# Query bias by matrix product, mask in the normalisation, and a re-ordered sync queue and drain in a two-layer attention and expert kernel

## Chip, cores and metric

One core of one Trainium2 chip. The metric is the device time of one execution in microseconds, the median of the runs shown.

## What is computed

The state `x` is [8, 256, 128] in float32; `ctx` is [8, 64, 128]. Four residual steps follow each other, each on the layer-normalised state:

```python
x = x + L0_xattn(layernorm(x), ctx)           # 16 heads of 8, out @ Wp + bp
x = x + L0_ffn(layernorm(x))                  # 16 experts, top 2 by logits, relu, hidden 256
x = x + L1_xattn(layernorm(x), ctx, masks)    # q = x @ Wq.T + bq, k with bk, v with bv, masked softmax
x = x + L1_ffn(layernorm(x))                  # 8 experts, top 2, capacity 256, gelu, hidden 512
```

The second attention masks keys by a mask per batch and by a mask per query row.

## The kernel before

The work is cut by batch: 8 batches of 256 rows, two tiles of 128 rows each. There are five stages.

1. *First attention.* A software pipeline of rounds, one batch a round. In round i, TensorE makes the scores of batch i+1 (`scores`, four quarters), the transposed scores of batch i (`scores_T`, four quarters), the query product of batch i+2 (`q_product`), the values and their transposes of batch i, and the routing of batches i-1 and i-2 (`router`, `ranks`). Each engine has its own list: `order(L)` for TensorE and for ScalarE, `iteration` and `second_iteration` for VectorE. The query is split into three bfloat16 parts: high on ScalarE (`q_high`), the rest on VectorE (`rest_query`), middle on ScalarE (`q_middle`), low on VectorE (`low_query`). The sync queue then copies the parts into `qst` by six transfers a batch (`q_rows`, L434), which `scores` waits for. GpSimd scatters the normalised rows into the experts' bins in DRAM.
2. *First experts.* 62 blocks of 128 rows, two halves of 31. TensorE turns a block (L817), multiplies by the first weights (L827) and the second (L836); VectorE adds the bias (`result`, L1533) and copies weights; the sync queue loads blocks eight ahead (`load_block`) and writes results (`keep_results`, L483). Between the blocks, at fixed steps s, lie leftovers of the first attention, the table of the second half, the second layer's keys and values (`second_k`, `second_v`), its masks (`live_keys`, `live_queries`) and the start of the second attention.
3. *Second attention.* As the first, with `order(1)` and `second_iteration`. Its query product is followed by `bias_query` on VectorE (L1172), which adds `bq` and multiplies with the mask of live queries into `qf`; `q_high` waits for that. GpSimd gathers the first experts' results (L1937), VectorE adds them (`add_rows`; for batches 6 and 7 ScalarE scales them and VectorE adds in `add_scaled`, L1076), and GpSimd scatters rows by slot (`send_second`, L1926). A batch's scatter waits for its slots (`slots`, L1203), for ScalarE's `shares`, and, in GpSimd's order, for the rows of the next batch (`second_copy`).
4. *Drain.* The rounds after the last query: scores and then values stop, routing goes on. `last_counts` closes it, then 36 products of no use keep TensorE's clock (`warm_up`, L888).
5. *Second experts and sum.* Eight windows of 256 rows, then results are scattered, loaded and added.

In the first attention the sync queue's list is `steps(0, [(q_rows, 2), (later, None), (weight_pairs, None)])`: in round i the query of batch i+2, then `later` (inputs of the second layer; the clears of the bins, 512 KB a command, in rounds 1, 4 and 5), then `weight_pairs`, where each pair of experts is four commands and a pad fill of 138 KB (`fill`, L394):

```python
for b in ((), (), (0, 1), (2,), (3,), (4, 5), (6,), (7,))[i]:
    ffn_weights(L, b)
    fill(L, b)
```

TensorE's list of a round of the second attention:

```python
return [(scores_T, 0, 0), (scores, 1, 0), (xn_transpose, 2), (scores_T, 0, 1), (scores, 1, 1), (q_product, 2),
        (scores, 1, 2), (scores_T, 0, 2), (warm_rows, None), (scores_T, 0, 3), (scores, 1, 3), (ranks, -2),
        (max_transpose, 1), (values, 0), (xl_transpose, -1), (o_transpose, 0), (router, -1)]
```

Each engine works through its list in order, so a wait holds everything behind it on that engine. The reciprocal of the sums (`inverse_sums`, L1096) is the first VectorE operation of a round and is used below to mark its start.

Of the kernel before, what the change touches and what calls it, by code (L numbers as in the profile page):

```python
# [56 lines left out]
def tensors(nc, ctx):  # L57
# [30 lines left out]
    m.bq = sb("bq", [P, 1])  # L88
# [39 lines left out]
    m.qf = sb("qf", [P, 2, S])  # L128
# [65 lines left out]
def mixture_kernel(nc, a, out):  # L194
    with ExitStack() as ctx:
# [50 lines left out]
        sem.qf_ok = ctx.enter_context(nc.semaphore("qf_ok"))  # L246
# [121 lines left out]
        def _(sp):  # L368
# [68 lines left out]
            load_x(2)  # L437

            def later(L, i):
# [4 lines left out]
                if i == 1:  # L444
                    clear(0, 0)
                    clear(0, 1)
                    for dst, src in ((wk[1][:], a["L1_xattn_Wk"]), (wv[1][:], a["L1_xattn_Wv"]), (m.bk[:], a["L1_xattn_bk"])):
                        sp.dma_start(dst, src).then_inc(sem.in_l1, 16)
                if i == 2:
                    for dst, src in ((m.bv[:], a["L1_xattn_bv"].partition_broadcast(P)), (m.bq[:], a["L1_xattn_bq"]),  # L450
# [36 lines left out]
            for J in range(NB0):  # L487
# [4 lines left out]
                if J in (2, 6, 10, 14):  # L492
                    empty_rows(J // 4)
                if J == 19:
# [40 lines left out]
        def _(pe):  # L535
# [57 lines left out]

            def block_rows(h):
# [16 lines left out]
            def q_product(L, b):  # L611
# [5 lines left out]
                read["PJ"] = (sem.qf_ok, b + 1) if L else (sem.qr_ok, n + 1)  # L617
                mm(PJ[:, 0:S], wq[L][:], m.xnT[:, n % 2, :]).then_inc(sem.q_ps, 1)  # L618
# [171 lines left out]
            def order(L):  # L790
                if L == 0:
# [5 lines left out]
                        (scores, 1, 2), (scores_T, 0, 2), (warm_rows, None), (scores_T, 0, 3), (scores, 1, 3), (ranks, -2),  # L797
# [45 lines left out]
            for s in range(NB0 + 2):  # L843
# [32 lines left out]
                if s == 24:  # L876
                    block_rows(1)
                if s in (48, 54):
# [7 lines left out]
            steps(1, order(1), first=0)  # L886
            last_counts()
            warm_up(PA[0], 36)  # L888
# [41 lines left out]
        def _(dve):  # L930
# [63 lines left out]
            def live_queries(g):  # L994
# [3 lines left out]
                   ALU.min).then_inc(sem.live_ok, 1)  # L998

# [168 lines left out]
            def bias_query(b):  # L1168
                n = B + b
                dve.wait_ge(sem.q_ps, n + 1)  # L1170
                dve.wait_ge(sem.live_ok, 4)
                stt(m.qf[:, n % 2, :], PJ[:, 0:S], m.bq[:, 0:1], m.live[:, b, :], ALU.add, ALU.mult).then_inc(sem.qf_ok, 1)  # L1172

            def rest_query(L, b):
                n = B * L + b
                dve.wait_ge(sem.qh_ok, n + 1)
                tt(m.qr[:, n % 2, :], m.qf[:, n % 2, :] if L else PJ[:, 0:S], m.qh[:, n % 2, :], ALU.subtract).then_inc(sem.qr_ok, 1)
# [74 lines left out]

            def shifts(L, b):
# [825 lines left out]
```

## Time and profile before

| what | value |
|---|---|
| median of 3 runs | 338.3 us (338.09 to 339.64) |
| the profiled execution | 337.33 us, its span 335.5 us |
| mean granted TensorE clock | 0.944 of full |
| busy: PE, DVE, ACT, POOL | 263.2, 231.8, 181.2, 146.5 us |
| chain that ended last, by engine | PE 42%, DVE 23%, DMA 10%, issue 10%, SPq 4%, ACT 4%, POOL 3% |
| DMA | 46.24 MB, mean 138 GB/s |

PE is TensorE, PEld its weight loads, DVE VectorE, ACT ScalarE, POOL GpSimd, SPq the sync engine's queue of DMA commands. In a timeline a row is: start, duration of the row's instructions together, engine, line, operation, output <- inputs with shapes, count, and in brackets the idle time before it with what ended it. Durations of neighbouring rows overlap, since instructions are pipelined; the pitch is the distance of two starts. In the chain, a piece ends where the next one starts.

### The profile page before, as it was taken

How to read it: one execution, taken by the hardware profiler on the slowest of the kernel's cores; microseconds unless marked ns; L12 is line 12 of the kernel's file. 1: busy time of each engine (PE TensorE's matmuls, PEld its weight loads, DVE VectorE, ACT ScalarE, POOL GpSimd, SP SyncE). 2: the span in 40 equal slices, each digit the busy share in tenths (PEclk: the TensorE clock that was granted, in tenths of full speed). 3: DMA queues.
4: the chain of work that ended last, by engine and by line, in shares of the span. 5: the costliest groups of instructions: out<-in, count | busy, mean ns of one | idle time of the engine just before them, and what ended most of it. 6: DMA issues, size and time to landing. Idle time of an engine off the chain costs nothing.

```text
span 335.5 us, 7726 instructions
## 1 busy us (share of the span) xinstructions
PE 263.2 (78%) x2153; PEld 198.1 (59%) x2169; DVE 231.8 (69%) x945; ACT 181.2 (54%) x515; POOL 146.5 (44%) x176
## 2 busy tenths in 40 slices
PE   6567899699778989798999777888888468999500
PEld 2435566455558788687989555565655234899500
DVE  7878798678876677577777759999887721234324
ACT  2476767465456746556788465777655220745100
POOL 7260005523463712426870067555555772154600
PEclk9879999989999999999999999999999959999955
DMA  8332466757984555926555326544454114111157
GB/s 197 84 73 78 126 181 187 215 149 199 274 255 140 172 174 152 189 67 157 156 145 142 105 70 212 135 130 140 139 154 144 52 53 110 52 39 42 32 156 235
DMA packets 66906, 46.24 MB, mean 138 GB/s; under 512 B 8624, under 2 KB 62256, under 8 KB 66864
## 3 DMA queue, kind: packets, MB, share of 16 engines
q1 hardware_dynamic: 62048, 37.37, 40.3%
q0 software_dynamic: 3680, 7.71, 8.0%
q10 hardware_dynamic: 1136, 0.66, 0.9%
q8 instruction: 19, 0.31, 0.4%
q14 instruction: 23, 0.19, 0.2%
HBM read 22.01 MB, written 15.84 MB: 113 GB/s over the span
## 4 chain that ended last, share of the span: by engine, by line
PE 42%; DVE 23%; DMA 10%; issue 10%; SPq 4%; ACT 4%; POOL 3%; DVEq 1%; ACTq 1%; POOLq 0%
PE ps L836 7%; PE ps L827 6%; DVE mx L1032 6%; PE ps L904 4%; PE ps L913 4%; DMA qst<-ql 4%; SPq L434 3%; DMA w<-ys 2%; PE ps L618 2%; PE ps L690 2%; PE ps L698 2%; PE ps L817 2%; PE ps L637 2%; PE ps L675 1%; DMA xb<-xs 1%
## 5 line engine op out<-in xcount | busy, mean ns | idle before, releaser
L1901 POOL DMA_INDIRECT xs<-xl,slot x32 | 31.6, 987 | 43.6 <-DVE slot L1203 35.7
L1937 POOL DMA_INDIRECT hT<-ys,yrow x32 | 34.9, 1091 | 34.2 <-issue 27.0
L1032 DVE TENSOR_REDUCE mx<-ps 128x8 bf16<-128x512 f32 x64 | 43.1, 684 | 9.3 <-PE ps L637 9.0
L1829 ACT ACTIVATE oT<-ps,b 128x128 f32<-128x128 f32 x124 | 38.8, 365 | 15.5 <-PE ps L827 13.2
L1738 ACT ACTIVATE pT<-ps 128x512 f32<-128x512 f32 x64 | 37.7, 592 | 15.0 <-PE ps L676 14.1
L836 PE MATMUL ps<-w,oT 128*128 x248 | 40.9, 287 | 1.4 <-ACT oT L1829 0.6
L827 PE MATMUL ps<-xbT,w1b 128*128 128x128 f32 x248 | 38.4, 277 | 1.0 <-DVE yb L1533 0.7
L1926 POOL DMA_INDIRECT xs<-xl,slot x32 | 32.0, 1002 | 13.4 <-issue 7.9
L836 PEld LDWEIGHTS ps<-w,oT 128*128 128x128 f32 x248 | 32.5, 191 | 6.2 <-issue 5.7
L827 PEld LDWEIGHTS ps<-xbT,w1b 128*128 128x128 f32 x248 | 32.8, 192 | 2.4 <-ACT xbT L1673 1.6
L1673 ACT ACTIVATE xbT<-ps 128x128 f32<-128x128 f32 (+1 forms) x70 | 20.1, 288 | 22.8 <-PE ps L817 11.3
L676 PE MATMUL ps<-qst,kst 128*128 128x256 bf16 x128 | 32.0, 277 | 0.0
L637 PE MATMUL ps<-kst,qst 128*128 128x128 bf16 x256 | 24.5, 220 | 7.7 <-DMA qst<-ql 4.4
L1533 DVE TENSOR_TENSOR yb<-ps,b 128x128 f32<-128x128 f32 x62 | 17.9, 288 | 18.1 <-PE ps L836 17.6
L2021 POOL DMA_INDIRECT ys<-yb,xb x16 | 15.6, 977 | 24.9 <-DVE yb L1652 22.2
L637 PEld LDWEIGHTS ps<-kst,qst 128*128 128x128 bf16 x256 | 18.7, 100 | 12.1 <-issue 4.8
L1525 DVE COPY w1b<-w 128x256 f32 x62 | 19.0, 307 | 5.4 <-PE ps L827 3.0
L1882 ACT ACTIVATE hT<-ps,b 128x256 f32<-128x256 f32 x32 | 14.2, 474 | 11.7 <-PE ps L904 11.7
L690 PE MATMUL ps<-pT,vb 128*32 128x256 f32 x256 | 17.2, 384 | 1.5 <-ACT pT L1738 1.4
L817 PE MATMUL ps<-ident,xb 128*128 128x128 f32 x62 | 17.1, 278 | 1.4 <-DMA xb<-xs 1.4
L541 PE MATMUL ps<-onesb 128*128 128x512 bf16 x54 | 17.1, 487 | 1.1 <-DVE onesb L940 1.1
L1992 POOL TENSOR_TENSOR x<-x,bp 128x256 f32<-128x256 f32 x8 | 6.4, 796 | 24.7 <-DMA xs<-hT 24.5
(241 smaller groups left out, 616.7 us busy)
## 6 DMA issues: line engine op xcount, KB each, us to landing
w<-in_L_ffn_W SPq DMA_DIRECT2D x24, 256.0 KB
xb<-xs SPq DMA_DIRECT2D x62, 64.0 KB, 2.9
ys<-yb SPq DMA_DIRECT2D x14, 256.0 KB, 2.8
qst<-qh SPq DMA_DIRECT2D x45, 64.0 KB, 2.6
xs<-hT SPq DMA_DIRECT2D x4, 512.0 KB, 4.4
w<-in_L_ffn_W SPq DMA_DIRECT2D x16, 128.0 KB
ys<-hT SPq DMA_DIRECT2D x4, 512.0 KB, 3.6
w<-ys SPq DMA_DIRECT2D x8, 256.0 KB, 7.1
```

Source lines behind the costliest of these rows:

```text
L637: i = mm(o[:, c * P:(c + 1) * P], m.qst[:, n % 3, 4 * g + c, t * P:(t + 1) * P], m.kst[:, b, 4 * g + c, :, :], start=(L == 0), stop=True, ...
L676: i = mm(o, m.kst[:, b, 2 * u + c, :, :], m.qst[:, n % 3, 2 * u + c, :], start=False, stop=True, skip_group_check=True)
L690: i = mm(PO[r:r + 32, (c // 4) * S:(c // 4 + 1) * S], vb[L][:, b, c, :], m.pT[:, c, :])
L817: pe.transpose(PA[J % 2][:, 0:P], m.xb[:, J % U, 0:D], m.ident[:]).then_inc(sem.bx_ps, 1)
L827: i = mm(to_bank(J)[:, g * P:(g + 1) * P], m.w1b[:, J % 4, g * P:(g + 1) * P], m.xbT[:, J % 2, 0:P])
L836: i = mm(to_bank(J)[:, F0:F0 + D], m.h0[:, J % 2, g * P:(g + 1) * P], m.w2_0[:, g, bass.ds(e * D, D)], start=(g == 0), stop=(g == 1))
L1032: dve.tensor_reduce(m.mx[:, n % 2, u // 2, 8 * (u % 2):8 * (u % 2) + 8], PA[u % 2][:].rearrange("p (h k) -> p h k", h=8), AX.X, ALU.max).t ...
L1738: fn(m.pT[:, 2 * u:2 * u + 2, :].rearrange("p c q -> p (c q)"), PT_[u % 2][:], ACT.Exp, scale=SCALE).then_inc(sem.pT_ok, 1)
L1829: i = fn(m.h0[:, J % 2, g * P:(g + 1) * P], [PT_[0], PT_[1], PO][J % 3][:, g * P:(g + 1) * P], ACT.Relu, bias=m.b1_0[:, bass.ds(e, 1), g])
L1901: pool.indirect_dma_start(xs0[b // SPLIT], bass.IndirectOffsetOnAxis(ap=m.slot[:, 2 * b + t, k:k + 1], axis=0), m.xl[:, b % XLB, 0, t, 0:D ...
L1926: pool.indirect_dma_start(xs1, bass.IndirectOffsetOnAxis(ap=m.slot[:, 2 * b + t, k:k + 1], axis=0), xl[:, k, t, :], None, bounds_check=E1N ...
L1937: pool.indirect_dma_start(m.yl[:, b % 4, k, t, :], None, ys0[b // SPLIT], bass.IndirectOffsetOnAxis(ap=m.yrow[:, 2 * b + t, k:k + 1], axis=0),
```

## The change

- *Query bias.* `bias_query` and `qf` go. The bias is loaded as one row, split once into three bfloat16 parts (`query_bias`, VectorE, step 24 of the first experts), and added by three products with one partition, bias part times the row of live queries, onto the query product in PSUM. `q_high` and `rest_query` of the second layer read PSUM.
- *Mask.* The factor of live queries is now in the normalisation: `live_columns` makes a column of it by 16 products of one column (TensorE, step 34) and a minimum (VectorE, step 38); `live_scale` multiplies the inverse deviation by it, ahead of `shifts`; ScalarE's `normal` uses the product `rl`.
- *Sync queue.* The clears of the first half are issued in the setup, behind `load_x(2)` and ahead of batch 2's query. Weight pairs: one in round 1 and one in round 2. The eight pad fills move to blocks 16 to 23 of the first experts.
- *Ranks.* On TensorE `ranks` moves from behind the fourth scores to behind the third transposed scores. On VectorE `own_ranks` comes before the fourth maximum, `rank_sums` and `slots` right behind it.
- *Drain.* Once there are no scores to make, `residual` and the moments come ahead of `largest` and `chosen` on VectorE. On TensorE the first two transposed scores of batch 7 come ahead of the transposes and the router of the round before. The warm-up has 26 products.

```diff
-            def fill(L, b):
-                if b == 0:
-                    sp.wait_ge(sem.in_place, 16 * 4)
+            def fill(b):
...
             q_rows(0, 1)
             load_x(2)
+            clear(0, 0)
+            clear(0, 1)
...
                 if i == 1:
-                    clear(0, 0)
-                    clear(0, 1)
...
-                for b in ((), (), (0, 1), (2,), (3,), (4, 5), (6,), (7,))[i]:
+                for b in ((), (0,), (1,), (2,), (3,), (4, 5), (6,), (7,))[i]:
                     ffn_weights(L, b)
-                    fill(L, b)
...
+                if J == 16:
+                    sp.wait_ge(sem.in_place, 16 * 4)
+                if 16 <= J < 16 + E1N:
+                    fill(J - 16)
...
+            def live_columns():
+                after_read("PM")
+                read["PM"] = (sem.lc_ok, 1)
+                for t in range(NT):
+                    i = mm(PM[:, t:t + 1], m.keep[:, t // QT, t % QT * P:(t % QT + 1) * P], m.onesb[0:S2, 0:1])
+                i.then_inc(sem.lc_ps, 1)
...
-                read["PJ"] = (sem.qf_ok, b + 1) if L else (sem.qr_ok, n + 1)
-                mm(PJ[:, 0:S], wq[L][:], m.xnT[:, n % 2, :]).then_inc(sem.q_ps, 1)
+                read["PJ"] = (sem.qr_ok, n + 1)
+                if n == B:
+                    pe.wait_ge(sem.bq_ok, 1)
+                i = mm(PJ[:, 0:S], wq[L][:], m.xnT[:, n % 2, :], start=True, stop=(L == 0), skip_group_check=True)
+                if L == 1:
+                    for part in range(3):
+                        i = mm(PJ[:, 0:S], m.bqs[:, part, :], m.live[0:1, b, :], start=False, stop=(part == 2), skip_group_check=True)
+                i.then_inc(sem.q_ps, 1)
...
-                        (scores, 1, 2), (scores_T, 0, 2), (warm_rows, None), (scores_T, 0, 3), (scores, 1, 3), (ranks, -2),
+                        (scores, 1, 2), (scores_T, 0, 2), (ranks, -2), (warm_rows, None), (scores_T, 0, 3), (scores, 1, 3),
...
-            steps(1, order(1), first=0)
+            steps(1, order(1), first=0, end=B - 2)
+            steps(1, order(1)[:-3], first=B - 2, end=B - 1)
+            scores_T(1, B - 1, 0)
+            scores_T(1, B - 1, 1)
+            xl_transpose(1, B - 3)
+            o_transpose(1, B - 2)
+            router(1, B - 3)
+            steps(1, order(1)[4:5] + order(1)[7:], first=B - 1, end=B)
+            steps(1, order(1), first=B)
             last_counts()
-            warm_up(PA[0], 36)
+            warm_up(PA[0], 26)
...
+            def query_bias():
+                bh, bm, bl = (m.bqs[:, part, :] for part in range(3))
+                then(copy(bh, m.bqf[:]))
+                then(tt(m.bqf[:], m.bqf[:], bh, ALU.subtract))
+                then(copy(bm, m.bqf[:]))
+                then(tt(m.bqf[:], m.bqf[:], bm, ALU.subtract))
+                copy(bl, m.bqf[:]).then_inc(sem.bq_ok, 1)
...
-            def bias_query(b):
...
+            def live_scale(b):
+                p = b % 2
+                at["scale"] = mark(tt(m.rl[:, p, :], m.rs[:, 0, p, :], m.lc[:, b, :], ALU.mult))
...
+                if on(add) and not on(scored):
+                    residual(1, add)
+                    add_moments(1, add)
                 if on(done_):
                     largest(1, done_)
-                if on(add):
+                if on(add) and on(scored):
                     residual(1, add)
+                if on(add) and not on(scored):
+                    add_mean(1, add)
...
-                if on(query):
-                    bias_query(query)
...
+                if on(done_):
+                    own_ranks(1, done_)
                 if on(scored):
                     maximum(1, scored, 3)
                 if on(done_):
-                    own_ranks(1, done_)
+                    rank_sums(1, done_)
+                if on(done_):
+                    slots(1, done_)
                 if i <= B:
                     newton(1, i)
+                if on(fresh):
+                    live_scale(fresh)
...
-                if on(done_):
-                    rank_sums(1, done_)
...
-                if on(done_):
-                    slots(1, done_)
```

## Rows read from the trace of the kernel before

**Rows 1.** Timeline of VectorE, first attention: the reciprocal of each round

```profile
52.20 0.36 DVE L1096 RECIPROCAL rec<-ps 128x32 f32<-128x32 f32 x1
...
61.52 0.35 DVE L1096 RECIPROCAL rec<-ps 128x32 f32<-128x32 f32 x1
...
73.88 0.36 DVE L1096 RECIPROCAL rec<-ps 128x32 f32<-128x32 f32 x1 [0.24 <-PE ps L698]
```

**Rows 2.** Timeline of the sync queue: query parts of batches 2 and 5

```profile
29.16 1.83 SPq L434 DMA_DIRECT2D qst<-qh  x3
...
57.73 1.84 SPq L434 DMA_DIRECT2D qst<-qh  x3
```

**Rows 3.** Timeline of TensorE and ScalarE around batch 5's query, first attention

```profile
55.01 0.70 PE L618 MATMUL ps<-xnT,wq 128*128 128x256 f32 x2
...
55.74 0.38 ACT L1673 ACTIVATE qh<-ps 128x256 bf16<-128x256 f32 x1
...
64.70 0.38 PE L637 MATMUL ps<-kst,qst 128*128 128x128 bf16 x4 [2.17 <-DMA qst<-ql]
...
66.52 1.12 PE L618 MATMUL ps<-xnT,wq 128*128 128x256 f32 x2
```

**Rows 4.** Chain of waits, in order of time: start us, us, what

```profile
32.31 2.39 DMA qst<-ql
...
60.90 3.55 DMA qst<-ql
...
227.63 0.18 DVE t L1230
...
232.03 0.11 PE ps L675
```

**Rows 5.** Timeline of TensorE and VectorE, a round of the second attention

```profile
228.37 0.60 DVE L1241 TENSOR_SCALAR xl<-x,mv,rs 128x128 f32<-128x128 f32 x2
...
230.28 0.33 DVE L1096 RECIPROCAL rec<-ps 128x32 f32<-128x32 f32 x1
...
231.42 0.38 PE L637 MATMUL ps<-kst,qst 128*128 128x128 bf16 x4 [0.34 <-issue]
...
233.43 0.48 DVE L1172 SCALAR_TENSOR_TENSOR qf<-ps,bq,live 128x256 f32<-128x256 f32 x1
...
235.40 0.39 PE L637 MATMUL ps<-kst,qst 128*128 128x128 bf16 x4
235.63 0.17 PE L765 MATMUL ps<-oh,upper 128*128 128x8 bf16 x1
...
235.81 0.17 PE L768 MATMUL ps<-s,minus 128*128 128x8 bf16 x1
...
235.83 0.69 DVE L1032 TENSOR_REDUCE mx<-ps 128x8 bf16<-128x512 f32 x1
...
239.41 0.36 DVE L1096 RECIPROCAL rec<-ps 128x32 f32<-128x32 f32 x1 [1.14 <-PE ps L698]
```

**Rows 6.** Stretch of the rounds: length; busy PE, PEld, DVE, ACT, POOL; clock; DMA

```profile
203.50:248.40 44.90, 37.13 (x374) 26.64 (x377) 41.15 (x169) 30.95 (x83) 25.30 (x35) 1.00 0.51 143
```

**Rows 7.** Timeline of VectorE, TensorE and GpSimd, drain

```profile
256.97 0.36 DVE L1096 RECIPROCAL rec<-ps 128x32 f32<-128x32 f32 x1 [1.08 <-PE ps L698]
...
259.40 0.13 DVE L1166 TENSOR_TENSOR s<-s,oh 128x16 bf16<-128x16 bf16 x1
...
260.72 1.07 PE L690 MATMUL ps<-pT,vb 128*32 128x256 f32 x16 [0.70 <-ACT pT L1738]
...
263.52 0.99 POOL L1926 DMA_INDIRECT xs<-xl,slot  x1 [1.06 <-issue]
...
272.47 10.41 PE L541 MATMUL ps<-onesb 128*128 128x512 bf16 x36
...
277.94 0.97 POOL L1926 DMA_INDIRECT xs<-xl,slot  x1 [0.30 <-issue]
```

**Rows 8.** Waits of the sync queue: who waited for whom, total us, times, longest

```profile
SPq L483 <- DVE yb L1533: 28.9, 13, 3.7
```

More of the change, by code:

```diff
@@ L87, in tensors @@
     m.bp = sb("bp", [P, P])
-    m.bq = sb("bq", [P, 1])
+    m.bqf = sb("bqf", [1, P])
+    m.bqs = sb("bqs", [1, 3, P], BF16)
+    m.lc = sb("lc", [P, B, QT])
+    m.rl = sb("rl", [P, 2, QT])
     m.bk = sb("bk", [P, 1])
@@ L127, in tensors @@
     m.xnT = sb("xnT", [P, 2, S])
-    m.qf = sb("qf", [P, 2, S])
     m.qr = sb("qr", [P, 2, S])
@@ L877, in _ @@
                     block_rows(1)
+                if s == 34:
+                    live_columns()
                 if s in (48, 54):
@@ L998, in live_queries, with live_columns @@
                    ALU.min).then_inc(sem.live_ok, 1)
+            def live_columns():
+                dve.wait_ge(sem.lc_ps, 1)
+                ts(m.lc[:], PM[:, 0:NT].rearrange("p (b t) -> p b t", b=B), 1.0, None, ALU.min).then_inc(sem.lc_ok, 1)
+                dve.wait_ge(sem.lc_ok, 1)
+            def query_bias():
[5 more added lines that the diff above has]
+                copy(bl, m.bqf[:]).then_inc(sem.bq_ok, 1)
             def mask_rows(g):
@@ L1251, in second_rows @@
                 j.then_inc(sem.pair_ok, 1)
+            def live_scale(b):
+                p = b % 2
+                at["scale"] = mark(tt(m.rl[:, p, :], m.rs[:, 0, p, :], m.lc[:, b, :], ALU.mult))
             def shifts(L, b):
                 p = (B * L + b) % 2
-                stt(m.shift[:, p, :], m.mv[:, 0, p, :, 0], -1.0, m.rs[:, 0, p, :], ALU.mult, ALU.mult).then_inc(sem.norm_ok, 1)
+                if L:
+                    need(at["scale"])
+                stt(m.shift[:, p, :], m.mv[:, 0, p, :, 0], -1.0, m.rl[:, p, :] if L else m.rs[:, 0, p, :], ALU.mult,
+                    ALU.mult).then_inc(sem.norm_ok, 1)
             def iteration(L, i):
@@ L1342, in second_iteration @@
                     maximum(1, scored, 0)
-                if on(add):
+                if on(add) and on(scored):
                     add_moments(1, add)
@@ L1346, in second_iteration @@
                     tally(1, done_)
-                if on(add):
+                if on(add) and on(scored):
                     add_mean(1, add)
-                if on(query):
-                    bias_query(query)
                 if on(done_):
@@ L1610, in _ @@
                     second_keys((s - 34) // 2)
+                if s == 24:
+                    query_bias()
+                if s == 38:
+                    live_columns()
                 if s in (33, 35, 37, 39):
@@ L1622, in _ @@
                     newton(1, (s - 46) // 6 - 3)
+                    live_scale((s - 46) // 6)
                     shifts(1, (s - 46) // 6)
-                if s in (51, 57):
-                    bias_query((s - 51) // 6)
                 if s in (53, 59):
@@ L1690, in normal @@
                 for t in range(QT):
-                    i = fn(m.xn[:, n % 2, t, :], m.x[:, 2 * b + t, :], ACT.Identity, scale=m.rs[:, 0, n % 2, t:t + 1],
+                    i = fn(m.xn[:, n % 2, t, :], m.x[:, 2 * b + t, :], ACT.Identity,
+                           scale=m.rl[:, n % 2, t:t + 1] if L else m.rs[:, 0, n % 2, t:t + 1],
                            bias=m.shift[:, n % 2, t:t + 1])
```

18 lines of the change are left out of this document (8 added, 10 removed).

## The prediction

> **What bounds the kernel now.** I read the busy time by stage, then the chain of waits, then the engine timelines where the chain runs. Four stretches matter.
>
> *First attention.* Reciprocals come once a round. Two of them are 12.36 us apart (61.52 to 73.88), the two before 9.32 [rows 1]. Why: the high part of batch 5's query is worked out on ScalarE at 55.74 and out at 56.12, but the sync queue takes it up only at 57.73, behind two weight pairs and two pad fills [rows 2, 3]. Its last part goes out at 60.90 and needs 3.55 us to land, so TensorE stands 2.17 us, and then runs at the lower clock: a query product takes 1.12 us, 0.70 before the stand [rows 3, 4].
>
> *First experts.* Two products after another with hardly a stand: what TensorE is given there is added to the time, but for one spot each where it waits for VectorE's table and for a block load.
>
> *Second attention, rounds.* From batch 3's reciprocal at 230.28 to batch 4's at 239.41 are 9.13 us [rows 5]. VectorE is busy 41.15 of 44.9 us [rows 6], which speaks for taking work off it. But TensorE issues without a gap from 231.42 to the fourth scores, which end at 235.40 + 0.39 = 235.79, and VectorE's fourth maximum starts at 235.83 [rows 5]. So TensorE sets that maximum, with VectorE right behind it.
>
> *Drain.* GpSimd scatters almost without rest from 263.52 to its last scatter at 277.94. It could not start earlier, as ScalarE's shares for batch 5 stand behind the sums of batch 7, and these behind the last value product, at 260.72 [rows 7].
>
> **The change, part by part** (a gain is negative).
>
> *Clears and weights.* In round 2 the sync queue issues one weight pair instead of two, and no fill. Batch 5's query is then taken up when it is ready, at 56.17 instead of 57.73: 1.56 earlier. Landing: 2.39 is a light row, 3.55 is today's [rows 4]; I take 2.9, as half the traffic is left: 0.65 more. Both together take the 2.17 us stand away, and with it the lower clock behind it. So the round comes down to its neighbour's length: 12.36 - 9.32 = -3.04. I add 0.2 for the next round, whose query lands sooner too. Ends: -1.56 (landing and clock stay) and -4.0 (the round after gains as much as the landing, 1.0, on top). The two clears move in front of batch 2's query in the same queue. They are two commands of 0.61 each (1.84 for three [rows 2]) in a pause that ends at 29.16 [rows 2]; without that pause they would cost 1.2. Sum: -3.2.
> [...]
>
> *Expert stage.* The query products of batches 0 and 1 get three one-partition products of 256 columns each. No row has one partition: from below, the 8-column rank products follow each other by 0.026 (235.63 to 235.81 for eight [rows 5]), from above, a 256-column product takes 0.11 [rows 4]. I take 0.11, as the column count is theirs: 2 x 0.33 = 0.66; the low end is 0.16. The skill sides with the upper end: in "TensorE: Matmul & The Clock Gate", section "LDWEIGHTS", a load goes by its columns and not by the contraction, so that one partition saves nothing. `query_bias` is five small operations, each waiting for the one before, at 0.18 and more a step [rows 4]: 0.9, in the blocks where VectorE works out the second half's table and TensorE needs it; ends 0 and 1.1. The mask's scale puts one such step, 0.2, before a shift on the chain. The two removed `bias_query` lay beside TensorE's work: 0. The eight fills, 0.6 each, are covered by the queue's 28.9 us of waits for expert results [rows 8]; if one block load comes late behind them, it costs about 1. `live_columns`, 16 products of one column, 0.4 us, stands before a block load that TensorE waits for: 0. Sum: 0.66 + 0.9 + 0.2 = +1.8.
>
> *Rounds.* VectorE loses the biased query, 0.48 [rows 5], and gets 0.1 for the scale. But 0.33 (bias products) and 0.21 (eight rank products) now stand before the fourth scores on TensorE: the fourth maximum starts 0.54 later. Behind it, rank sums and slots, about 0.3, now precede the variance and the rows out, and the own ranks, 0.09, no longer do; with 0.1 for the scale the rows come 0.33 later. In a round that also adds scaled rows, the next reciprocal hangs on these rows (228.37, then 230.28 [rows 5]): 0.54 + 0.33 = 0.87. In one that does not, it hangs on the maxima's transpose, the values and their transpose: 0.54 less 0.05 for the own ranks, 0.49. The five rounds with a query: the first hangs on the gather: 0. The second adds scaled rows, but starts with a query's landing, which comes 0.8 earlier, since ScalarE takes the query from PSUM without waiting for VectorE: 0.1. The third: 0.87. The fourth and fifth: 0.98. Sum: +2.0. Ends: -1.5 (VectorE is the bound, each round -0.3) and +3.0.
>
> *Drain.* Two moves work against each other. Two transposed scores of batch 7 now precede the transposes of batches 5 and 6, which brings the last value product forward, but batch 6's reciprocal 0.7 back. And batch 5's rank products now stand in front of batch 7's fourth transposed scores. They wait for the running counts: today 2.43 after batch 6's reciprocal (256.97 to 259.40 [rows 7]), in the new order 2.9, as the moments come first. So counts at 257.66 + 2.9 = 260.56, ranks 260.85, fourth transposed scores to 261.65, ScalarE's weights 0.6, last value product at 262.3 instead of 260.72: +1.6. GpSimd's run starts as much later. Batch 6's scatters wait for batch 7's rows too, and these come 5.3 after their reciprocal instead of 4.4 (slots and the wait for ranks are ahead of them). Sum: +1.7. Ends: -0.75 (the ranks never wait) and +2.5.
> Ten of the 36 warm-up products go. They end at 272.47 + 10.41 = 282.88 [rows 7] and cover only waiting for the experts' rows: 0, and see rival 3.
>
> **Sum:** -3.2 + 1.8 + 2.0 + 1.7 = +2.3. The profiled execution took 337.33 us (span 335.5), 0.97 under the median of 338.3. So 339.6 on its base and **340.6** on the median's, which I predict; own range 338.8 to 342.5.
>
> **Rivals.**
> 1. *Faster: TensorE's order does not bind.* The place is the fourth maximum. If it starts when VectorE is ready, each of five rounds gains 0.3 (-1.5), and in the drain the ranks find their counts ready (-0.75); with -3.2, and +0.9 in the experts (the products and the scale, the table hidden), -4.5: 333.8. For it: VectorE busy nine tenths. Against: TensorE's gapless run up to 0.04 us before that maximum. It decides once TensorE has over 0.54 us of slack before the fourth scores. 0.22.
> 2. *Halves cancel.* The rounds as forecast, but the ranks do not hold up the last value product: -3.2 + 1.8 + 2.0 - 0.75 = -0.15: 338.2. For it: the counts need be only 1.6 earlier. 0.23.
> 3. *Worse: the clock.* With 26 products TensorE may stand some 2 us before the experts. The 2.17 us stand was followed by products at the lower clock [rows 3]; each query product lost 0.42 there (1.12 against 0.70), and four products of that size at the start of the experts would lose 1.7: 342.3. Against: the warm-ups themselves run partly at the lower clock, 0.29 each on the mean (10.41 / 36), so 26 last long. The section "HAM oscillation" of the page on TensorE warns of such stands before dense work; the row of 1.12 agrees that they cost. 0.10.
> 4. *The first stage gives its issuing only,* -1.6 for -3.2: 342.2. 0.05.
> The forecast has 0.40.
>
> **Numbers.** A measurement of this kernel tells about 0.5%, 1.7 us, from no change. Slower: 0.30 of the forecast's 0.40, rivals 3 and 4: 0.45. Same: its other 0.10 and 0.21 of rival 2: 0.31. Faster: rival 1 and the rest of rival 2: 0.24. The range for 8 in 10 takes in rivals 2 to 4, their errors, and the near half of rival 1: 334.8 to 343.3.
>
> **What the profile after would show.** Right: the 12.36 us round at 9.3 to 9.8 and the 2.17 us stand gone; the third to fifth round of the second attention at 9.6 to 10.0, VectorE idle before the fourth maximum; in the drain TensorE idle before a rank product that waits for the counts, the fourth transposed scores behind it. Wrong: rounds of 9.0 or less; a last value product within 3.8 us of batch 6's reciprocal; a first stage that ends less than 1.6 or more than 4 us earlier.

## The result and the profile after

The changed kernel took 345.62 us in the median of four executions (343.75 to 347.61), the kernel before beside it 338.96: ratio 1.0199, 95% interval 1.0133 to 1.0265. Measured again at the end it was 345.92 us, 1.0206 (1.0160 to 1.0252). The profiled execution took 345.21 us, span 343.4, 7.9 more than before. The forecast was 340.6, with 343.3 as the upper end: the right side, a third of the size. Medians take all executions; ratios and intervals leave out those over 1.5% above the fastest of their kernel.

Two executions of this kernel differ by more than many of its parts cost, so a stretch is compared over all profiles. VectorE's 16 reciprocals cut each profile into stretches. "Setup" is the first reciprocal's time, "att. 1" reciprocals 1 to 8, "r4" the fourth gap in it, "experts" 8 to 10 (with the first round of the second attention), "r2-5" 10 to 14, "drain" 14 to 16, "tail" from there to the end, all in us.

| profile | setup | att. 1 | r4 | experts | r2-5 | drain | tail |
|---|---|---|---|---|---|---|---|
| before | 33.79 | 67.63 | 12.36 | 110.46 | 36.50 | 14.82 | 72.30 |
| after | 35.09 | 67.03 | 9.44 | 112.13 | 38.43 | 17.05 | 73.67 |
| e1 queue part | 34.13 | 65.70 | 9.79 | 110.35 | 37.24 | 14.81 | 72.37 |
| e2 bias | 33.92 | 66.61 | 11.77 | 111.25 | 37.03 | 14.82 | 71.97 |
| e3 ranks, drain, 26 | 34.55 | 69.95 | 13.41 | 111.08 | 37.61 | 17.47 | 73.84 |
| e4 after, 36 | 35.73 | 65.41 | 9.44 | 113.33 | 39.58 | 17.89 | 72.36 |
| e5 ranks | 34.27 | 67.58 | 12.00 | 110.68 | 37.34 | 15.40 | 72.13 |
| e6 drain order | 35.01 | 67.38 | 11.47 | 111.05 | 36.76 | 15.40 | 72.60 |
| e7 after, 36, last ranks late | 35.59 | 65.34 | 9.43 | 113.48 | 38.47 | 16.47 | 72.85 |
| e8 queue part, quiet | 36.05 | 65.48 | 9.43 | 111.58 | 36.70 | 14.80 | 70.89 |
| e9 queue part, fills back | 34.41 | 65.78 | 9.80 | 109.56 | 37.24 | 14.80 | 71.91 |
| e10 fills only | 36.63 | 66.37 | 10.46 | 112.65 | 36.71 | 14.81 | 71.83 |
| e11 queue part, fills early | 36.06 | 65.25 | 9.44 | 109.97 | 37.01 | 14.81 | 72.00 |
| e12 as e7, fills early | 34.53 | 66.35 | 10.46 | 111.90 | 38.06 | 15.53 | 72.83 |
| e13 after again | 34.41 | 65.75 | 9.80 | 112.10 | 38.29 | 16.96 | 74.19 |
| e14 after, fills back | 34.11 | 65.25 | 9.43 | 112.89 | 38.18 | 17.05 | 74.12 |
| e15 e9 and bias | 35.90 | 65.72 | 10.48 | 110.95 | 36.96 | 14.82 | 71.95 |
| e16 e15 and drain order | 34.37 | 65.81 | 9.82 | 110.77 | 37.05 | 15.40 | 72.90 |
| e17 before, 26 | 35.46 | 69.47 | 11.82 | 112.36 | 36.84 | 14.81 | 73.66 |
| e18 weights only | 36.58 | 67.11 | 9.79 | 111.55 | 36.17 | 14.81 | 71.58 |

*First attention.* The sync queue of the kernel after, in the round whose query came late [rows 2]:

```profile
52.92 1.45 SPq L392 DMA_DIRECT2D w<-in_L_ffn_W  x3
54.41 0.47 SPq L392 DMA_DIRECT2D b<-in_L_ffn_b  x1
57.65 2.18 SPq L436 DMA_DIRECT2D qst<-qh  x3
59.88 1.32 SPq L436 DMA_DIRECT2D qst<-qm  x2
61.25 0.60 SPq L436 DMA_DIRECT2D qst<-ql  x1
```

After one weight pair the queue is free at 54.88 and takes up the query at 57.65, just after ScalarE has it. TensorE's stand of 2.17 us [rows 3] is gone, and this gap between reciprocals is 9.44 us. But the stage ends 0.70 later than before (eighth reciprocal at 102.12 for 101.42): the setup is 1.3 longer, the third gap 0.6 (9.93 for 9.32) and the sixth 1.4. VectorE of before, then VectorE and GpSimd of after, show operations behind the first two:

```profile
17.12 2.49 DVE L957 TENSOR_SCALAR kst<-krep,hmask 96x2048 bf16<-96x2048 bf16 x2
```

```profile
17.02 4.27 DVE L986 TENSOR_SCALAR kst<-krep,hmask 96x2048 bf16<-96x2048 bf16 x2
57.63 0.71 DVE L1207 TENSOR_TENSOR s<-four,s 128x16 bf16<-128x16 f32 x1
...
17.17 1.82 POOL L2046 TENSOR_TENSOR x<-x,bp 128x256 f32<-128x256 f32 x2
18.94 1.79 POOL L2024 MEMSET vb<- 128x2048 f32 x1
57.54 0.76 POOL L2046 TENSOR_TENSOR x<-x,bp 128x256 f32<-128x256 f32 x1
```

Of the two masked-keys operations of after the first took 0.72 us and the second 3.63; it ends at 21.29, after GpSimd's clear ends at 20.73. The sum at 57.63 takes 0.71 (0.18 before) and ends when GpSimd's addition, begun 0.09 earlier, does. In the sixth gap (11.37 for 10.00) it is the clock; a stretch, its length, each engine's busy time, then PEclk, DMA share and GB/s:

```profile
89.50:92.50 3.00, 2.55 (x19) 1.18 (x20) 1.57 (x11) 0.87 (x3) 0.99 (x1) 0.51 1.04 331
```

PEclk is 0.51, the 1.2 GHz level; the same work before ran at 1.00, 2.4 GHz. Behind a stand of 0.90 us, 13 value products take 1.91 us; before, behind one of 0.74, they took 1.03.

The clears in front of batch 2's query show in other profiles. The sync queue and TensorE of e1, the queue's part alone:

```profile
29.50 2.56 SPq L432 DMA_DIRECT2D qst<-qh  x3
...
36.02 0.61 PE L638 MATMUL ps<-kst,qst 128*128 128x128 bf16 x8 [1.49 <-DMA qst<-ql]
```

Before, these three commands took 1.83 us [rows 2] and TensorE stood 0.76. In five of the twelve profiles with the clears early (e1, e9, e12, e13, e16) TensorE stands 1.49 to 1.55 us here and the first gap is 10.55 to 10.61; in the other seven, and in all eight without them, the stand is 0.76 to 0.95 and the gap 9.82 to 10.02.

*Experts.* The sync queue among the blocks, first a row of before, then of after (padrow is a fill), and TensorE of after:

```profile
137.44 1.64 SPq L476 DMA_DIRECT2D xb<-xs  x3
```

```profile
139.73 0.41 SPq L477 DMA_DIRECT2D xb<-xs  x1
140.19 0.45 SPq L396 DMA_DIRECT2D xs<-padrow  x1
140.82 0.35 SPq L477 DMA_DIRECT2D xb<-xs  x1
141.22 0.45 SPq L396 DMA_DIRECT2D xs<-padrow  x1
141.86 0.34 SPq L477 DMA_DIRECT2D xb<-xs  x1
142.24 0.98 SPq L396 DMA_DIRECT2D xs<-padrow  x2
143.26 0.45 SPq L484 DMA_DIRECT2D ys<-yb  x1
...
143.52 0.30 PE L836 MATMUL ps<-ident,xb 128*128 128x128 f32 x1 [1.29 <-DMA xb<-xs]
```

TensorE turns the blocks in the order of their loads. Counted so, the block that it stands for at 143.52 is the 29th, loaded at 139.73; before, the same load went out at 137.44, the first of three, and TensorE did not wait for it. Of the 2.29 us, 0.54 are the stage's later start (its transposes near 118 us); four fills of 0.43 to 0.46 us, issued between 130.50 and 135.0, are 1.8.

*Second attention, fourth round of five with a query*, TensorE and VectorE of after, against [rows 5]:

```profile
236.52 0.49 PE L636 MATMUL ps<-live,bqs 1*128 1x256 bf16 x3
236.94 0.39 PE L653 MATMUL ps<-sel,mb 128*128 128x512 bf16 x1
237.83 0.17 PE L784 MATMUL ps<-oh,upper 128*128 128x8 bf16 x1
239.33 0.39 PE L656 MATMUL ps<-kst,qst 128*128 128x128 bf16 x4
...
238.96 0.43 DVE L1222 TENSOR_TENSOR ql<-qr,qm 128x256 bf16<-128x256 f32 x1 [0.48 <-ACT qm L1726]
239.76 0.69 DVE L1076 TENSOR_REDUCE mx<-ps 128x8 bf16<-128x512 f32 x1 [0.27 <-PE ps L656]
```

The three bias products occupy TensorE for 0.42 us (236.52 to 236.94). The fourth maximum comes 6.25 us after the reciprocal at 233.51, 0.70 later than before (5.55) where 0.54 was forecast, and VectorE waits 0.27 for it, as well as 0.48 for ScalarE's middle part, which used to be hidden behind the biased query.

*Drain and second experts*, TensorE of after, against [rows 7]:

```profile
262.62 0.27 PE L695 MATMUL ps<-qst,kst 128*128 128x256 bf16 x1
264.97 0.17 PE L784 MATMUL ps<-oh,upper 128*128 128x8 bf16 x1 [2.08 <-DVE s L1210]
265.17 0.27 PE L694 MATMUL ps<-mb,sel 128*128 128x256 bf16 x1
266.46 1.42 PE L709 MATMUL ps<-pT,vb 128*32 128x256 f32 x16 [0.69 <-ACT pT L1792]
268.57 1.12 PE L717 MATMUL ps<-ident,oT 128*128 128x128 f32 x4
...
280.02 7.78 PE L546 MATMUL ps<-onesb 128*128 128x512 bf16 x26
290.50 0.41 PE L925 MATMUL ps<-ident,xb 128*128 128x128 f32 x2 [2.70 <-DMA xb<-xs]
291.38 3.44 PE L933 MATMUL ps<-xbT,w 128*128 128x256 f32 x8 [0.47 <-ACT xbT L1726]
```

The rank products wait 2.08 us for the counts, the last batch's fourth transposed scores stand behind them, and the last value product starts 4.67 us after batch 6's reciprocal (261.79), not 3.75. It then runs partly at the lower clock: 1.42 us (1.07 before), the transposes 1.12 (0.66). The 26 warm-ups end at 287.80, TensorE stands 2.70 us, and the experts' first eight products take 3.44 us where before they took 1.99. The granted clock from 291.38 to 294.80 is 0.57; in the same work before it was 1.00.

### The profile page after: what moved, and what is told of

It reads as the page before. It is cut to its first block, busy times and chain, and to the rows that moved or that the text cites. A ratio compares the mean times of both kernels' runs of the same rounds, so it can differ in the third digit from the quotient of the medians.

```text
span 343.4 us, 7783 instructions
## 1 busy us (share of the span) xinstructions
PE 269.8 (79%) x2183; PEld 201.0 (59%) x2199; DVE 234.4 (68%) x951; ACT 181.5 (53%) x515; POOL 145.3 (42%) x176
## 4 chain that ended last, share of the span: by engine, by line
PE 47%; DVE 22%; issue 9%; DMA 9%; SPq 5%; ACT 4%; POOL 2%; ACTq 1%; DVEq 1%; POOLq 0%
PE ps L855 7%; PE ps L846 6%; DVE mx L1076 5%; PE ps L933 5%; PE ps L942 4%; PE ps L656 3%; PE ps L694 2%; PE ps L695 2%; DMA ys<-yb 2%; DMA w<-ys 2%; SPq L436 2%; PE ps L709 2%; PE ps L717 2%; PE ps L633 2%; PE ps L836 2%
## 5 line engine op out<-in xcount | busy, mean ns | idle before, releaser
L1955 POOL DMA_INDIRECT xs<-xl,slot x32 | 31.5, 985 | 59.9 <-DVE slot L1241 52.0
L1883 ACT ACTIVATE oT<-ps,b 128x128 f32<-128x128 f32 x124 | 38.7, 363 | 15.3 <-PE ps L846 13.4
L1980 POOL DMA_INDIRECT xs<-xl,slot x32 | 31.4, 980 | 14.2 <-issue 12.3
L709 PE MATMUL ps<-pT,vb 128*32 128x256 f32 x256 | 18.5, 406 | 1.4 <-ACT pT L1792 1.4
L933 PE MATMUL ps<-xbT,w 128*128 128x256 f32 x64 | 16.8, 409 | 1.1 <-ACT xbT L1726 1.1
L1702 DVE TENSOR_TENSOR yb<-ps,b 128x256 f32<-128x256 f32 x8 | 3.4, 425 | 19.5 <-PE ps L942 19.5
```

Source lines behind the costliest of these rows:

```text
L709: i = mm(PO[r:r + 32, (c // 4) * S:(c // 4 + 1) * S], vb[L][:, b, c, :], m.pT[:, c, :])
L933: mm(m.ps[g][:, 0:S], m.w1_1[:, e, g * P:(g + 1) * P], m.xbT[:, e % 2, :]).then_inc(sem.eh_ps, 1)
L1883: i = fn(m.h0[:, J % 2, g * P:(g + 1) * P], [PT_[0], PT_[1], PO][J % 3][:, g * P:(g + 1) * P], ACT.Relu, bias=m.b1_0[:, bass.ds(e, 1), g])
L1955: pool.indirect_dma_start(xs0[b // SPLIT], bass.IndirectOffsetOnAxis(ap=m.slot[:, 2 * b + t, k:k + 1], axis=0), m.xl[:, b % XLB, 0, t, 0:D ...
L1980: pool.indirect_dma_start(xs1, bass.IndirectOffsetOnAxis(ap=m.slot[:, 2 * b + t, k:k + 1], axis=0), xl[:, k, t, :], None, bounds_check=E1N ...
```

## The experiments

Ratios are to the kernel before on the same chip. Unless said otherwise an edit is made to the kernel before.

**One part at a time.** e1 is the diff's `SP` part: clears, weights, fills. e2 is the bias by matmul with the scaled mask. e3 is the rest.

```
-                for b in ((), (), (0, 1), (2,), (3,), (4, 5), (6,), (7,))[i]:
+                for b in ((), (0,), (1,), (2,), (3,), (4, 5), (6,), (7,))[i]:
```

> The kernel before with the sync queue's part of the change alone (clears early, one weight pair a round, pad fills among the experts). Theory 1, the forecast's sum: the round of 12.36 us comes down to about 9.4, the last reciprocal of the first attention comes about 3 us earlier than the 101.42 of before, and the total is about 3 us less (ratio 0.991). Theory 2, what the trace after shows is tied to this part: VectorE's masked keys are again stretched to 4.3 us by GpSimd's work beside them, and the clock falls again in the sixth round, so that this reciprocal comes at 101.4 to 102.2 and the total stays within 1 us of before (ratio 0.997 to 1.003).

338.86 us, 0.9991 (0.9961 to 1.0021). The fourth round is theory 1's, 9.79, but the eighth reciprocal comes at 99.83, 1.6 earlier and not 3. The clock stayed up in the sixth round, and the masked keys took 2.38 us, so theory 2's reason is not there; its total is. 3 us were forecast; 0.3 by the ratio and 1.2 by the medians came.

> The kernel before with the query bias by three one-partition products and the mask in the normalisation's scale, and nothing else of the change. Theory 1, TensorE's order sets the fourth maximum: the products, about 0.42 us a query, stand before the fourth scores; 0.9 in the expert stage for batches 0 and 1, and 0.3 to 0.5 in each of the rounds that have a query: +2.5 to +3.5 us in all (ratio 1.007 to 1.010). Theory 2, VectorE sets it: it loses 0.48 us of biased query a round, and the total is 1 to 1.5 us less (ratio 0.996).

339.33 us, 1.0006 (0.9965 to 1.0046): neither, the interval lies between theory 2's 0.996 and theory 1's 1.007. By trace experts +0.8, rounds +0.5, half of theory 1's price.

> The kernel before with the ranks in mid-round, the new order of the drain and 26 warm-up products, and nothing else. Theory 1: the rank products cost 0.2 to 0.4 a round, the drain 1.7 to 2.2 because they wait for the running counts ahead of the last batch's fourth transposed scores, and the second experts begin at the lower clock for 1.4: +3.5 to +5 us (ratio 1.010 to 1.015). Theory 2, the drain as the change's order would have it: the last batches come earlier and the total is 0 to 1 us less (ratio 0.997 to 1.000).

345.79 us, 1.0138 (1.0076 to 1.0200): theory 1 by time. Its first attention has no edit in it, and still takes 2.3 us longer than before's: that much can lie between two profiles of the same code.

**The warm-ups.** e4 is the kernel after with `warm_up(PA[0], 36)`.

> The changed kernel with 36 warm-up products ahead of the second experts, as before the change, instead of 26. Theory 1, the stand of 2.70 us ahead of the experts makes their first turn run at the lower clock (3.44 us for eight products that took 1.99 before): with 36 products, about 10.4 us, the stand is gone and the first turn takes 2.0, 1.4 us less in all (344.2). Theory 2, the warm-ups cover only waiting: no difference (345.6), or 0.5 us more if they end after the experts' rows have landed.

344.98 us, 1.0162 (1.0119 to 1.0206), too near to after's 1.0199 to tell by time. Theory 1 by trace: no stand over 0.81 us before the experts' rows, first turn 1.99, tail 72.36 for 73.67. e17 is the kernel before with 26:

> The kernel before with 26 warm-up products ahead of the second experts instead of 36, and nothing else. Theory 1 (rival 3 of the forecast): TensorE stands 2.7 to 3.4 us before the experts' first rows, the first turn's eight products take 3.4 to 3.8 us instead of 1.99, and from the last reciprocal to the end it takes 73.4 to 74.0 us instead of 72.3: +1.2 to +1.6 us (ratio 1.004). Theory 2: the ten products cover only waiting, and the low clock in the changed kernel comes from its longer drain: the first turn takes 2.0, ratio 1.000.

341.15 us, 1.0076 (1.0026 to 1.0126): theory 1's 1.004 lies in the interval, theory 2's 1.000 does not; the medians differ by 0.85 us. TensorE of e17:

```profile
289.10 0.41 PE L896 MATMUL ps<-ident,xb 128*128 128x128 f32 x2 [2.98 <-DMA xb<-xs]
289.98 3.38 PE L904 MATMUL ps<-xbT,w 128*128 128x256 f32 x8 [0.47 <-ACT xbT L1673]
```

The granted clock from 289.90 to 293.40 is 0.58. The ten products did not only cover waiting; they kept the clock for the products behind it, 1.4 us. (Its profiled execution, 344.45 us, is 3.3 over its median, and is left out of the means below for the first attention and the experts.)

**Ranks and drain apart.** e5 moves the ranks alone, in `order(1)` and `second_iteration`; e6 has the drain's order alone.

```
-(scores_T, 0, 2), (warm_rows, None), (scores_T, 0, 3), (scores, 1, 3), (ranks, -2),
+(scores_T, 0, 2), (ranks, -2), (warm_rows, None), (scores_T, 0, 3), (scores, 1, 3),
```

> The kernel before with the ranks in mid-round alone (rank products before the fourth transposed scores, own ranks before the fourth maximum, rank sums and slots before the variance). Theory 1: each round with rank products pays 0.21 on TensorE and, through the later rows out, up to 0.3 more; four or five rounds, +1 to +2 us in all (ratio 1.003 to 1.006), and nothing is added in the drain (last two reciprocals 14.8 us after that of batch 5, as before). Theory 2: most of the loss of the ranks-and-drain kernel comes from here, because the ranks wait for the running counts in every late round: +3 us or more.

Six executions, no interval: two at 337.55 and 339.19 us, four at 342.80 to 345.25; the kernel before beside them has 338.70 in the median, and goes from 335.99 to 343.73. So the total tells nothing. By trace (the execution of 339.19) +0.84 in rounds 2 to 5, and +0.58 in the drain against theory 1's nothing there; theory 2's 3 us are not in it.

> The kernel before with the new order of the drain alone: the last batch's first two transposed scores early, moments before the gate's sums in the last rounds, the ranks still behind the fourth transposed scores, 36 warm-up products. Theory 1: without the ranks in front of them the fourth transposed scores do not wait for the running counts (no stand of 2.08 us), the last value product comes 3.0 to 3.8 us after batch 6's reciprocal, and the total is -1 to +0.3 us against before (ratio 0.997 to 1.001). Theory 2: the order of the transposes and moments itself costs: +1.5 us or more.

338.50 us, 1.0001 (0.9959 to 1.0042): theory 1 by time. The last values start 3.45 us after batch 6's reciprocal (4.67 in after), still the drain took 15.40, 0.58 more: TensorE stands 1.59 us for the counts behind the fourth transposed scores.

e7 is e4 with the last round's ranks behind the fourth transposed scores:

```
-            steps(1, order(1)[4:5] + order(1)[7:], first=B - 1, end=B)
+            late = order(1)
+            steps(1, late[4:5] + late[7:8] + late[9:12] + late[8:9] + late[12:], first=B - 1, end=B)
```

> The changed kernel with 36 warm-up products and, in the last round of the drain alone, the rank products behind the fourth transposed scores. Theory 1: the stand of 2.08 us for the counts no longer stands before the last values; with the lower clock that follows it gone too, the last reciprocal comes 6.0 to 6.4 us after batch 6's instead of 7.94 (8.89 with 36 warm-ups), and the total is 2 to 3 us under the changed kernel with 36 warm-ups: ratio to before about 1.009. Theory 2: the drain hangs on VectorE's later rows, and the total falls by less than 1 us.

343.62 us, 1.0146 (1.0064 to 1.0229); the total alone can't tell the theories apart. The drain fell from 17.89 to 16.47, its last gap from 8.89 to 7.06. The last values start at +3.46, as in e6, but take 1.94 us at a granted clock of 0.50. In e12, the same here, they start at +3.45 and take 1.07; its last gap is 6.30, as theory 1 has it, and its drain 15.53. So the ranks ahead of the scores cost 1.2 us, and the lower clock, which comes and goes, up to 0.9 on top.

**Chance in the first attention.** e8 is e1 with `pool.wait_ge(sem.kst_ok, 1)` before `add_bias(0)`, and in `first_half` after `block_rows(0)`:

```
+                    after_read("PM")
+                    keep_warm(PM, 4)
```

> The kernel before with the sync queue's part of the change, and two places kept from chance: GpSimd begins its additions and clears in the setup only when VectorE's first masked keys are done, and TensorE gets four warm-up products in the stand before the table's rows are read (sixth round of the first attention). Theory 1: the differences between executions in the first attention come from these two places; the masked keys take about 0.75 us each, the first reciprocal comes by 33.5 to 34.2, the sixth round is 9.9 to 10.1, and the median is 1 to 2 us under that of the queue part alone, with a smaller spread (ratio to before 0.993 to 0.996). Theory 2: the spread comes from elsewhere (how transfers land), and the median is as with the queue part alone (0.999).

338.24 us, 0.9997 (0.9957 to 1.0037): theory 1 fell. The masked keys took 0.743 to 0.750 us each, so the collision can be taken away, but the first reciprocal came at 36.05 all the same, the sixth round took 10.36, and the total did not move. The test is not clean: the wait also puts GpSimd's clear off, to 21.42 from 18.94 in after.

**The fills.** e9 is e1 with the fills left beside the weight pairs, e10 the fills' move alone, e11 e1 with the fills at blocks 4 to 11, e12 the same in e7.

```
-                if J == 16:
+                if J == 4:
                     sp.wait_ge(sem.in_place, 16 * 4)
-                if 16 <= J < 16 + E1N:
-                    fill(J - 16)
+                if 4 <= J < 4 + E1N:
+                    fill(J - 4)
```

> The kernel before with the clears early and one weight pair a round, the pad fills left with the weight pairs in the first attention. Theory 1, the fills among the experts' blocks hold up the block loads there: the stand for a block load near 142 us falls from the 1.3 to 2.3 us of the kernels with the fills there to 0.9 or less, the experts take 87.9 to 88.5 us from the last reciprocal of the first attention to the first scores of the second, and the fourth round is still 9.4 to 9.9; the median is 1.5 to 2.5 us under before (ratio 0.993 to 0.996). Theory 2: the fills cost nothing where they are, and the fourth round grows with a fill in front of its query: ratio 0.998 to 1.000.

335.84 us, 0.9914 (0.9882 to 0.9947): theory 1, and the lowest median of the study. Its 2.9 us are near the 3.2 forecast for the queue's part. TensorE of e9 near 142 us waits for no load; TensorE of e10 below it:

```profile
141.22 0.68 PE L827 MATMUL ps<-xbT,w1b 128*128 128x128 f32 x4 [0.65 <-DVE yb L1533]
```

```profile
145.90 0.30 PE L818 MATMUL ps<-ident,xb 128*128 128x128 f32 x1 [2.15 <-DMA xb<-xs]
```

> The kernel before with the pad fills alone moved among the experts' blocks. Theory 1: the fourth round of the first attention gives back about 1 us of its 12.36 (two fills of 0.5 less ahead of the query), and the experts take 0.5 to 1.3 us more, with a stand of 1.3 to 2.3 us for a block load near 142 us: ratio 0.999 to 1.001. Theory 2: only the gain is there: ratio 0.996 to 0.998.

339.56 us, 0.9976 (0.9934 to 1.0019): the value is theory 2's, the interval holds both. By trace theory 1: the stand is 2.15 us and the fourth round 10.46.

> The kernel before with the sync queue's part of the change, but the pad fills put behind the results of the experts' blocks 4 to 11 (about 105 to 120 us), where the queue has pauses, instead of 16 to 23. Theory 1: fourth round 9.4 to 9.9, no stand over 0.9 us for a block load near 142 us, the median 2 to 2.5 us under before (ratio 0.993 to 0.995), the best version of these. Theory 2: the fills' traffic (1.1 MB) delays the blocks and results wherever it stands: ratio 0.998 to 1.000.

336.68 us, 0.9923 (0.9889 to 0.9956): theory 1, but not better than e9. The eight fills cost little where the queue has pauses.

> The changed kernel with 36 warm-up products, the last rank products behind the fourth transposed scores, and the pad fills at the experts' blocks 4 to 11. Theory 1: the experts' stage loses the stand of 2.3 us for a block load and takes 88.4 to 89.2 us to the first scores instead of 90.7; the total is 1.3 to 2 us under that of the same kernel with the fills at blocks 16 to 23 (ratio to before 1.009 instead of 1.0146). Theory 2: the 2 us there come from the query bias's operations on VectorE and TensorE, and nothing changes (1.014).

341.76 us, 1.0064 (1.0029 to 1.0098): theory 1, though the interval overlaps e7's. The stand for the load near 142 us is gone (0.79 for VectorE there).

**Inside the whole change, on one chip.** e13 is the kernel after once more, e14 the same with the fills back, e15 e9 with the bias, e16 e15 with the drain's order, the ranks behind.

> The changed kernel as it is, timed beside the three that follow. Theory 1, the first measurement stands: 345 to 346.5 us, ratio 1.016 to 1.020, and in the trace an experts' stand for a block load near 143 us of 1.3 to 2.3 us, rank products that wait 2.08 us for the counts ahead of the last fourth transposed scores, and a stand of 2.5 us or more before the second experts. Theory 2, the four executions of before were a late draw: 342 to 344 (ratio 1.008 to 1.012).

345.92 us, 1.0206 (1.0160 to 1.0252): theory 1. (The load's stand is 0.35 us in this profile, not 1.3 to 2.3; 2.08 for the counts, 2.79 before the experts.)

> The changed kernel with the pad fills back beside the weight pairs, and nothing else undone. Theory 1, the fills are the step of the forecast that was 0 and is 2 to 2.8 us: the total is that much under the changed kernel on the same chip (343.0), and the experts with the first round of the second attention take 111.3 to 111.9 us between the reciprocals instead of 112.1 to 113.5. Theory 2, what the fills cost was seen only beside other parts: under 1 us.

344.55 us, 1.0169 (1.0123 to 1.0216): 1.4 us under e13, with intervals that overlap, between the theories. "Experts" is 112.89, but 1.2 of it are a lower clock at its start, in a part without edit (TensorE, windows of e14 and of e16):

```profile
100.00:104.00 4.00, 3.74 (x20) 3.50 (x20) 1.08 (x6) 1.67 (x7) 1.95 (x2) 0.59 0.30 92
```

```profile
101.00:105.00 4.00, 3.61 (x30) 3.18 (x30) 1.82 (x12) 2.76 (x11) 1.80 (x2) 1.00 0.55 182
```

> The kernel before with the clears early, one weight pair a round, the fills left where they were, and the query bias by matmul. Theory 1, the bias costs 0.8 in the experts and 0.5 in the rounds: +1.3 us against the same without the bias (335.9), 337.2, ratio 0.995. Theory 2, the bias is free once the queue is: ratio 0.991 to 0.992.

338.52 us, 1.0014 (0.9978 to 1.0051): neither; 3.4 us over e9's ratio, where the traces show +1.4 in the experts and -0.3 in the rounds (and +1.5 in the setup, where no edit is).

> The kernel of the run before with the new order of the drain as well, the ranks still behind the fourth transposed scores and 36 warm-up products: the whole change without the fills' move, the ranks' and the ten warm-ups. Theory 1: the drain's order costs 0.6 us by its two reciprocals (15.4 instead of 14.8), ratio 0.997; so all that is left of the changed kernel's loss over this one, 4 to 5 us beside the fills' 2.5, belongs to the ranks and the warm-ups. Theory 2: the drain's order costs 2 us or more beside the bias: ratio 1.001 or more.

339.39 us, 1.0013 (0.9978 to 1.0048), as e15's 1.0014: the drain's order costs nothing that the ratio shows, 0.58 in the drain by trace. (Theory 1's 0.997 took e15 to be 0.995.) e14 is 5.2 us over it: the ranks' move and the ten warm-ups together, 1.1 in the rounds, 1.7 in the drain and 1.2 in the tail by trace.

**The weights alone**, the first diff of this section without clears or fills:

> The kernel before with one weight pair a round in the second to fourth round and nothing else (clears and fills stay). Theory 1: this alone shortens the fourth round to 9.4 to 10.5 us and carries the gain; ratio 0.991 to 0.995. Theory 2: the clears, left in the second round, load the transfers there, and the gain needs both: ratio 0.996 to 0.999.

339.86 us, 1.0043 (0.9992 to 1.0093): above both theories. The fourth round is 9.79, but the third now has the late query. Sync queue of e18; the query's last part goes out at 54.91, and TensorE's next scores wait 1.24 us for it:

```profile
46.73 1.24 SPq L448 DMA_DIRECT2D wv<-in_L_xattn_Wv  x1
48.02 0.50 SPq L448 DMA_DIRECT2D bk<-in_L_xattn_bk  x1
48.56 1.51 SPq L388 DMA_DIRECT2D w<-in_L_ffn_W  x3
...
51.15 2.43 SPq L434 DMA_DIRECT2D qst<-qh  x3
...
54.91 0.60 SPq L434 DMA_DIRECT2D qst<-ql  x1
```

A pair was moved into a round whose queue still had the clears: as theory 2 says, the change needs both.

## Why the forecast was too low

By the table, means over the profiles that have a part against those without it (for the queue's part twelve and five: e10 and e18, which have a piece of it, and e17 left out):

| term | forecast | measured by traces |
|---|---|---|
| queue part, first attention | -3.2 | -2.1 (att. 1 65.74 against 67.83) |
| bias and scale, in the experts | +1.8 | +1.1 |
| fills among the blocks | 0 | +1.6 |
| rounds 2 to 5 | +2.0 | +1.7 |
| drain | +1.7 | +2.5, and +0.8 in the tail |
| 26 warm-ups for 36 | 0 | +1.2 |
| sum | +2.3 | +6.8; measured 6.7 and 6.9 |

So 4.5 us are missing in the forecast's sum. Two terms put at nothing, the fills (+1.6) and the warm-ups (+1.2), make over half of it; the drain is 1.6 dearer and the queue's gain 1.1 smaller; bias and rounds give 1.0 back. A row is a difference of means of single profiles, so the agreement of the sum to 0.1 is partly luck.

For the expert terms the stretch runs from TensorE's transposes near 118 us to reciprocal 10, which leaves out the clock's chance at its start: neither part 93.0 (6 profiles, 92.4 to 94.4), bias alone 94.1 (4), fills alone 94.5 (3), both 95.7 (4).

- *Queue part.* The mechanism was right: the fourth round fell from 12.2 (mean of five, 11.5 to 13.4) to 9.7 (mean of twelve), -2.5 where -3.04 was forecast, and the next round gave nothing (0.2 forecast). The clears, put at 0, go with a first gap 0.7 us longer in five of twelve profiles, and in none of those without them. The size, -2.1, lies between the forecast and rival 4's -1.6. In the one profile after, the stage ended 0.70 later, which the forecast had named as a sign of being wrong; what took the gain there is not tied to the edit. The setup varies from 33.8 to 36.6 without the clears early too, with a mean of 34.96 (7 profiles) against 35.03 (12). The third gap is 9.92 or 9.93 in all eight profiles in which the small sum takes 0.71 or 0.72, one of them e6, without the queue's part. The sixth is 11.3 to 11.4 in e3 and e17 too.
- *Fills: the first step that failed.* "Covered by the queue's 28.9 us of waits" took a sum over the whole stage for slack everywhere. Between 130 and 142 us the queue has block loads, results and the key loads close together, and eight fills of 0.43 to 0.49 us went there. The late block that I priced at about 1 us beside the sum is what came: stands of 1.3 to 2.3 us in six of seven profiles, 0.35 in e13. The kernel before already had a stand for another load, near 152 us. Both stands together are 1.1 to 1.4 us without fills there, 2.2 to 3.2 with them; with the bias 0.6 to 0.7, and 1.1 to 3.0: on the mean 1.6 more either way. Ratios say 2.6 (e1, e9) and 2.3 us (e1, e11), with intervals apart; 2.8 (e7, e12) and 1.4 (e13, e14), with intervals that overlap.
- *Bias.* The products took 0.42 a query, not the 0.33 of 0.11 each. Two of them and the scale's 0.2 are 1.0 of the 1.1 in the experts, so nothing is left of the 0.9 for `query_bias`. In the rounds the bias alone costs 0.2 and the ranks alone 0.7, both together 1.7; that each uses up slack which the other needs would explain it, and is not shown. The forecast's 2.0 was near; that the first round costs 0 was wrong (9.37 against 8.42): batch 0's transposes come 2.97 us later than before (204.03, 201.06), its reciprocal, which follows VectorE's sums of gathered rows, only 1.42, so a part of the experts' loss falls into this round.
- *Drain.* Its mechanism was there: 2.08 us for the counts, the last values at +4.67 where the forecast has 4.6, and +3.45 once the ranks stand behind the scores (e6, e7, e12). Its price was too small by 1.6. Not forecast: behind that stand the lower clock stretched the values and transposes by about 0.8, and the drain's new order by itself costs 0.6 in the drain and 0.7 in the tail (e6, e16).
- *Warm-ups: the second step put at nothing.* "Cover only waiting: 0" failed; rival 3, given 0.10 and priced at 1.7, came true beside the forecast, at 1.4 in e17's and after's first turn. I had set it against the forecast as an alternative, when it was a term that could be added. TensorE was to stand "some 2 us"; it stood 2.70 in after, 2.98 in e17. The Trainium skill, "TensorE: Matmul & The Clock Gate", section "HAM oscillation", warns of waits that make dense work start cold; 3.38 against 1.99 us for the same eight products agrees.
- *The range* up to 343.3 took in rivals 3 and 4 one at a time. The warm-ups, the fills, the drain and part of rival 4 came together, and four misses one way reached 345.6.

Open: how much the bias costs in all. e2 says 0.2 us and e15 against e9 3.4; the traces 1.1 in the experts and 0.2 in the rounds. The ranks' share of 5.2 us (e14, e16) is known by trace only. Why the lower clock came in some profiles and not in others behind the same stand of 1.59 us (e7, e12) is open too.

## What to carry to other kernels

A queue's idle time hides work only where it is idle: look at its rows in the very stretch where the work will be issued. Products of no use ahead of dense work are not waiting time; take them away only if the stand that is left leaves the clock up. A rival that can be true together with the forecast belongs in the sum, with its chance.

## What the hardware showed

Where VectorE and GpSimd work on the on-chip memory together, VectorE's operations can take longer. The two masked-keys operations took 1.41 us where GpSimd waited for them (e8), and 2.38 to 4.30 us in the other 19 profiles, beside its addition and clear. The small sum took 0.18 us where it began 0.04 to 0.06 before GpSimd's addition (before, e1) and 0.71 where it began 0.09 after it (after, e6), and then ended with it. The Trainium skill, "SBUF — State Buffer", section "SBUF: two separate sides", says that the shared port pair is an exclusive lock for a whole instruction, for whichever starts first; the row at 57.63 agrees.

The lower clock came in some profiles and not in others, at places that no edit touches, for 1.0 to 1.4 us each: in the sixth round in three of 20 profiles (11.31 to 11.39 us for 10.0 to 10.4), and at the start of the experts in e3, e5, e6 and e14 (18.2 to 18.3 us from reciprocal 8 to the transposes that follow at 117 to 125 us, at a granted clock of 0.91, for 16.8 to 17.2 at 1.00), and for longer in e17 (19.9 us at 0.82). The twelve executions of e9 spread over 3.7 us and those of e11 over 2.4, the 35 of the kernel before on the same chip over 7.7.
